# Narrower chunks and halves in the last head pair of a two-layer cross-attention kernel, and one weight split moved between the layers

## The edit

Four things in the last pair and one between the layers. The last pair's transposed probabilities go to four banks, one chunk of 128 context rows each, and each chunk (128x256) is evicted into its high and low parts by itself, where before two 128x512 evictions took two chunks each. Its mix goes to two banks, one half (j) each, and each half is evicted into its parts by itself, the first while the second is multiplied. ScalarE makes pair 15's value biases ahead of the high part of pair 15's mix, where before they stood behind it. Three fillers fewer are issued around pair 16 (one of two at place 0, both at place 2). And the split of block 13's key and query weights moves from behind layer 1's last step (ScalarE) and from behind the layer norm's reciprocal root (GpSimd) to within layer 1's last step and ahead of that root.

```diff
-START_FILL, QUERY_FILL, G_FILL, KEY_FILL = 11, 4, 4, (2, 0, 2, 2, 0, 5, 0, 5)
+START_FILL, QUERY_FILL, G_FILL, KEY_FILL = 11, 4, 4, (1, 0, 0, 2, 0, 5, 0, 5)
...
+        qT_bank = q_bank[:, 0:2 * QN].rearrange("p (h q) -> p h q", h=2)
...
+        last_pT = (pT_ps[:, 0], scores_ps[:, 1, 0:2 * QN].rearrange("p (h q) -> p h q", h=2), qT_bank, pT_ps[:, 2])
+        last_cmix = (cmix_ps[:, 0], g_ps[:, 0])
...
@@ gpsimd @@
                 else:
-                    split_lo(n0 - 1 + AHEAD[0], 0)
                     bias_products_of(n0)
...
                 if l + 1 == LAYERS:
                     split_lo(DOWN_BLOCK, 1)
+                else:
+                    split_lo(n0 + PAIRS - 1 + AHEAD[0], 0)
                 ln_rstd(l + 1)
@@ scalar @@
+            def last_probsT_hi():
+                act.wait_ge(c_done, LAST - 1)
+                for c in range(TC):
+                    act.wait_ge(t_done, 2 * LAST + c + 1)
+                    nc.scalar.activation(probsT[:, HI, c], last_pT[c], ACT.Copy).then_inc(t_hi, 1)
...
+            def last_cmix_hi():
+                for j in range(DC):
+                    act.wait_ge(c_done, LAST + j)
+                    nc.scalar.activation(last_cmS[:, HI, j], last_cmix[j], ACT.Copy).then_inc(c_hi, 1)
...
                         value_biases(n - 1)
+                    if n == LAST:
+                        cmix_hi(n - 1)
...
-                        probsT_hi(n)
+                        probsT_hi(n) if n < LAST else last_probsT_hi()
...
                     if n == LAST:
-                        cmix_hi(n)
+                        last_cmix_hi()
                         value_biases(n)
...
-                    if a < PAIRS and n < LAST:
+                    if l + 1 < LAYERS and a == PAIRS - 1:
+                        split_hi(n + AHEAD[0], 0)
+                    if a < PAIRS and n < LAST - 1:
                         cmix_hi(n)
                 if l + 1 < LAYERS:
-                    for half in range(2):
-                        split_hi(n0 + PAIRS - 1 + AHEAD[half], half)
+                    split_hi(n0 + PAIRS - 1 + AHEAD[1], 1)
@@ vector @@
+            def last_probsT_lo(c):
+                dve.wait_ge(t_hi, 2 * LAST + c + 1)
+                nc.vector.tensor_tensor(probsT[:, LO, c], last_pT[c], probsT[:, HI, c].bitcast(F32), ALU.subtract).then_inc(t_lo, 1)
...
+            def last_cmix_lo():
+                for j in range(DC):
+                    dve.wait_ge(c_hi, LAST + j)
+                    nc.vector.tensor_tensor(last_cmS[:, LO, j], last_cmix[j], last_cmS[:, HI, j].bitcast(F32), ALU.subtract).then_inc(c_lo, 1)
@@ tensor @@
+            def last_transposes():
+                pe.wait_ge(t_lo, 2 * LAST)
+                pe.wait_ge(v_add_done, LAST - 1)
+                for c in range(TC):
+                    if c == TC - 1:
+                        pe.wait_ge(x_added, LAST - 1)
+                    for h in range(2):
+                        if c == 0:
+                            pe.wait_ge(probs_ready, 2 * LAST - 1 + h)
+                        ins = nc.tensor.transpose(last_pT[c][:, h], probs[:, h, c * P:(c + 1) * P], ident[:])
+                    ins.then_inc(t_done, 1)
...
+            def last_mix():
+                pe.wait_ge(c_lo, LAST - 1)
+                for j in range(DC):
+                    for part, ready, context_parts in ((HI, t_hi, (LO, HI)), (LO, t_lo, (HI,))):
+                        for c in range(TC):
+                            if j == 0:
+                                pe.wait_ge(ready, 2 * LAST + c + 1)
+                            for s in context_parts:
+                                ins = nc.tensor.matmul(last_cmix[j], cS[:, s, c, j * P:(j + 1) * P], probsT[:, part, c],
+                                                       start=(c == 0 and (part, s) == (HI, LO)), stop=(c == TC - 1 and part == LO))
+                    ins.then_inc(c_done, 1)
...
-                pe.wait_ge(c_lo, n)
+                pe.wait_ge(c_lo, n if n < LAST else LAST + 1)
```

More of the change, by code:

```diff
@@ L914, in _ @@
                             shift_of(n + 1, h)
-                    if a < PAIRS:
+                    if n == LAST:
+                        for c in range(TC):
+                            last_probsT_lo(c)
+                    elif a < PAIRS:
                         for j in range(2):
@@ L922, in _ @@
                     if n == LAST:
-                        cmix_lo(n)
+                        last_cmix_lo()
                     if 1 <= a:
@@ L1145, in residual @@
                 pe.wait_ge(x_added, min(n, LAST - 1))
-                pe.wait_ge(t_lo, 2 * n + 2 if n < LAST - 1 else 2 * LAST + 2)
+                pe.wait_ge(t_lo, 2 * n + 2 if n < LAST - 1 else 2 * LAST + TC)
                 nc.tensor.matmul(out_ps, ident[:], x[:], start=True, stop=False)
@@ L1153, in attention_out @@
                 pe.wait_ge(x_added, min(n, LAST - 1))
-                pe.wait_ge(t_lo, 2 * n + 2 if layer_of(n)[1] == PAIRS - 1 else 2 * n + 4)
+                pe.wait_ge(t_lo, 2 * LAST + TC if n >= LAST - 1 else 2 * n + 2 if layer_of(n)[1] == PAIRS - 1 else 2 * n + 4)
                 pe.wait_ge(x_hi, n)
@@ L1196, in up_biases @@
                 pe.wait_ge(d_up_bias, 16)
-                pe.wait_ge(c_lo, UP_BLOCK - 1)
+                pe.wait_ge(c_lo, LAST + 1)
                 for i in range(UP_CHUNKS):
@@ L1254, in _ @@
                     if a < PAIRS:
-                        transposes(n)
+                        transposes(n) if n < LAST else last_transposes()
                     if a == 0:
@@ L1271, in _ @@
                     if a < PAIRS:
-                        mix_context(n, (lambda: query_transposes(n + 2)) if a == 0 else None)
+                        mix_context(n, (lambda: query_transposes(n + 2)) if a == 0 else None) if n < LAST else last_mix()
                         spread_transposes(n)
```

## The computation

```python
def _cross_attention(q_in, kv_in, wq, bq, wk, bk, wv, bv, wo, bo, bias_k, bias_v):
    qh = (q_in @ wq + bq).reshape(b, q_len, H, K)            # H = 16, K = 128
    kh = (kv_in @ wk + bk).reshape(b, t, H, K)               # t = 512
    vh = (kv_in @ wv + bv).reshape(b, t, H, K)
    kh = jnp.concatenate([kh, jnp.broadcast_to(bias_k, (b, 1, H, K))], axis=1)
    vh = jnp.concatenate([vh, jnp.broadcast_to(bias_v, (b, 1, H, K))], axis=1)
    weights = jax.nn.softmax(jnp.einsum('bqhk,bthk->bhqt', qh, kh) / jnp.sqrt(K), axis=-1)
    ctx = jnp.einsum('bhqt,bthk->bqhk', weights, vh).reshape(b, q_len, H * K)
    return ctx @ wo + bo

x = x + cross_attention(layer_norm(x), ctx, ...)             # layer 1
x = x + cross_attention(layer_norm(x), ctx, ...)             # layer 2
h = layer_norm(x)
x = x + gelu(h @ w_fc1 + b_fc1) @ w_fc2 + b_fc2
```

## Where the time went without the edit

| what | value |
|---|---|
| time, median of 3 (lowest, highest) | 215.17 us (214.76, 215.34) |
| time of the profiled execution | 215.3 us |
| its span, slowest core (all cores) | 213.7 us (212.9 to 213.7) |
| TensorE matmul busy | 205.7 us, 96% of the span |
| VectorE / ScalarE / GpSimd busy | 163.0 / 143.1 / 129.7 us |
| chain that ended last: TensorE, DMA, VectorE, ScalarE | 85%, 6%, 2%, 2% |
| granted TensorE clock, mean of each core | 0.998 to 1.000 |
| layer 1's last attention product to layer 2's first query product | 114.08 to 120.33 us |
| layer 2's last attention product to the first MLP product | 198.43 to 203.65 us |

### Its profile

The page is one execution under the profiler, slowest core; times in us unless marked ns, Lnnn a source line. Parts: engine busy times, 40 slices in busy tenths (PEclk is TensorE's granted clock), DMA queues, the critical chain, the costliest instruction groups (busy, mean ns, idle before and its releaser), DMA issues.

```text
span 213.7 us, 5465 instructions; the slowest of 8 cores (212.9 to 213.7 us)
## 1 busy us (share of the span) xinstructions
PE 205.7 (96%) x1391; PEld 184.5 (86%) x1391; DVE 163.0 (76%) x384; ACT 143.1 (67%) x305; POOL 129.7 (61%) x199
## 2 busy tenths in 40 slices
PE   6999999999999999999999999999999999989994
PEld 5767778899899999999898688899998999979884
DVE  1399869889999696888836688899999968774442
ACT  3477378688888584877747556589888768664440
POOL 1019459769989575738921793358898767529100
PEclk9999999999999999999999999999999999999999
DMA  5993899884658634363300047845553071100000
GB/s 79 282 332 97 206 271 305 220 216 156 144 155 206 158 111 143 102 134 116 100 3 0 0 64 221 239 124 150 140 131 100 0 192 47 64 2 0 3 0 25
DMA packets 11756, 26.91 MB, mean 126 GB/s; under 512 B 1456, under 2 KB 6336, under 8 KB 11728
## 3 DMA queue, kind: packets, MB, share of 16 engines
q1 hardware_dynamic: 11728, 26.57, 46.2%
HBM read 26.42 MB, written 0.15 MB: 124 GB/s over the span
## 4 chain that ended last, share of the span: by engine, by line
PE 85%; DMA 6%; issue 2%; DVE 2%; ACT 2%; POOL 1%; SPq 0%; DVEq 0%; ACTq 0%; POOLq 0%
PE cmix_ps L1115 22%; PE scores_ps L985 16%; PE g_ps L985 8%; PE pT_ps L1090 7%; PE x_ps L1126 7%; PE q_bank L985 7%; PE pT_ps L985 5%; DMA raw_kq<-weights 4%; PE cmix_ps L985 2%; DMA raw_kq<-first_weights 2%; PE q_bank L1011 2%; PE pT_ps L1098 2%; PE q_bank L1204 2%; PE pT_ps L1327 1%; PE x_ps L985 1%
## 5 line engine op out<-in xcount | busy, mean ns | idle before, releaser
L369 POOL TENSOR_TENSOR w_kq_parts<-raw_kq,w_kq_parts 128x256 fp32r<-128x256 f32 x64 | 47.2, 769 | 19.6 <-ACT w_kq_parts L462 18.7
L369 POOL TENSOR_TENSOR w_vo_parts<-raw_vo,w_vo_parts 128x256 fp32r<-128x256 f32 x72 | 50.9, 738 | 11.1 <-ACT w_vo_parts L462 11.0
L1115 PE MATMUL cmix_ps<-probsT,c_parts 128*128 128x256 f32 x384 | 49.8, 285 | 0.4 <-ACT probsT L505 0.4
L1115 PEld LDWEIGHTS cmix_ps<-probsT,c_parts 128*128 128x128 f32 x384 | 47.5, 191 | 0.9 <-issue 0.6
L490 ACT ACTIVATE cT_raw<-scores_ps,softmax_stats 128x512 f32<-128x512 f32 x33 | 22.7, 690 | 8.6 <-DVE softmax_stats L731 7.7
L722 DVE TENSOR_REDUCE softmax_stats<-scores_ps 128x1 f32<-128x512 f32 x33 | 22.5, 682 | 2.8 <-PE scores_ps L985 2.7
L755 DVE TENSOR_TENSOR probsT<-pT_ps,probsT 128x512 fp32r<-128x512 f32 (+1 forms) x34 | 21.2, 665 | 2.1 <-ACT probsT L505 1.7
L505 ACT ACTIVATE probsT<-pT_ps 128x512 fp32r<-128x512 f32 (+1 forms) x34 | 18.0, 583 | 6.7 <-PE pT_ps L1090 6.3
L747 DVE TENSOR_SCALAR cT_raw<-cT_raw,softmax_stats 128x512 f32<-128x512 f32 x32 | 19.2, 635 | 1.7
L462 ACT ACTIVATE w_vo_parts<-raw_vo 128x1024 fp32r<-128x1024 f32 x18 | 18.9, 1057 | 0.0
L462 ACT ACTIVATE w_kq_parts<-raw_kq 128x1024 fp32r<-128x1024 f32 x17 | 18.1, 1062 | 1.2 <-PE q_bank L985 0.6
(11 more groups left out here) (173 smaller groups left out, 405.8 us busy)
## 6 DMA issues: line engine op xcount, KB each, us to landing
raw_vo<-weights SPq DMA_DIRECT2D x19, 512.0 KB, 5.4
raw_kq<-weights SPq DMA_DIRECT2D x18, 512.0 KB, 7.0
pair_rows_sb<-query_rows SPq DMA_DIRECT2D x16, 128.0 KB, 4.7
pair_rows_sb<-key_shift_rows SPq DMA_DIRECT2D x16, 128.0 KB, 5.8
raw_kq<-first_weights SPq DMA_DIRECT2D x2, 256.0 KB, 5.0
cT_raw<-cT SPq DMA_DIRECT2D x1, 512.0 KB, 7.2
c_raw<-c_rows SPq DMA_DIRECT2D x1, 512.0 KB, 9.7
pair_rows_sb<-up_bias_row SPq DMA_DIRECT2D x1, 512.0 KB, 6.2
```

The costliest lines, as they stand in the source:

```text
L369: ins = nc.gpsimd.tensor_tensor(wS[half][:, s, LO, at], raw[half][:, n % RAW_SLOTS, at], wS[half][:, s, HI, at].bitcast(F32), ALU.subtract)
L1115: ins = nc.tensor.matmul(cmix_ps[:, j], cS[:, s, c, j * P:(j + 1) * P], probsT[:, part, c], start=(c == 0 and (part, s) == (HI, LO)), stop ...
```

## Expected

TensorE was taken to bound the kernel (96% of the span), waiting on evictions where the change acts. 215.17 - 1.15 (last pair) - 0.25 (between the layers) = 213.77, predicted as 213.8 us, range 213.1 to 214.9.

## Measured

Change in run time: -0.74%.

The changed kernel takes 213.67 us (213.49 to 213.73, 4 runs) against 215.12 us (214.76 to 215.34, 4 runs) before: 1.45 us less, a ratio of 0.9926 with a 95% interval of 0.9896 to 0.9955. The slowest core's span fell from 213.7 to 212.2 us, at a granted TensorE clock of 0.998 to 1.000 on every core in both profiles, so the clock plays no part.

A forecast was written before the change was run, and what follows sets the result against it.

The forecast's parts named there:

- 1.15 us gained in the last pair: Layer 2's last pair: value product 1.3 us earlier, less 0.1 to 0.2 us given back downstream; gain 1.15 us.
- 0.25 us between the layers: Between the layers: the fifth key weights' split moves before the norm, TensorE's 0.26 us wait goes; about 0.25 us stays.
- The value biases first, so that the transposes start 0.35 us earlier: Last pair's transposes: value biases no longer stand behind the previous pair's 0.60 us eviction; start about 0.35 us earlier than 189.41.
- The mix starts at 190.2 and ends at 193.4: Last pair's mix: released by one 128x256 chunk, previous pair's low part ending about 190.1; start 190.2 for 190.90, end 193.4.
- The second half needs two 0.4 us steps, and the value product starts 1.3 us earlier: After the last mix: first half hidden, second needs two 0.4 us steps and handovers; last value product about 194.5, not 195.83.
- VectorE's two sums in series give back 0.1 to 0.2 us: Downstream of the last value product: VectorE has both pairs' sums in series, which gives back 0.1 to 0.2 us.
- Between the layers the 0.26 us wait for the keys' weights goes, and about 0.25 us stays: TensorE's wait for the keys until 121.06 goes; hardly a gap afterwards, so about 0.25 us stays.
- What would have made it slower: ScalarE's narrow evictions, weight splits and halves queue, mix stalls, earlier split delays layer 1: 0.8 us, 216.0; slower 0.05.

## Review

### Why the prediction was right, and where its sum was not

The forecast was 213.8 us, from 1.15 us gained in the last pair and 0.25 us between the layers. Measured were 213.67 us: 0.91 us in the last pair and 0.57 us between the layers. The total held because one term was too large by 0.24 us and the other too small by 0.32 us; that the two misses cancelled was luck.

The main cause of the gain is that, behind the last head pair, the chain from probabilities to MLP product is made of narrower steps in a better order. The kernel with that part alone has the full 0.91 us from pair 15's transposes to the first MLP product (20.71 to 19.80 us) and took 214.42 us against 215.21. Taken back one at a time in the changed kernel, the chunk evictions lengthen that distance by 0.38 us (the kernel took 214.14 us), ScalarE's order by 0.24 us (214.07 us) and the halves by 0.23 us (213.79 us); that adds up to 0.85 of the 0.91. Below, times in this part of the kernel are counted from the start of pair 15's transposes.

The three fillers that were left out (one ahead of pair 16's transposes, two between the last two value products) were not put back in a run. In the kernel before they cost nothing by the trace: TensorE still waited for the value biases behind the first ones, and the two others were issued at 195.17, 1.00 us after the product ahead of them started, and take 0.23 us each, while the last value product started at 195.83. In the changed kernel the product ahead starts at 192.90, so by the same distances (an estimate) two fillers would hold the last value product until 192.90 + 1.00 + 0.46 = 194.36 instead of 194.08. Some 0.3 us of what chunks, order and halves gain at this product therefore hangs on leaving these two out.

**The value biases first, so that the transposes start 0.35 us earlier.** The mechanism held, the size was 0.26 us: transposes of pair 16 at 6.21 us, before at 6.47. ScalarE has two things to do there, 0.8 us of biases and a 0.6 us eviction, and TensorE waits for the biases alone.

**The mix starts at 190.2 and ends at 193.4.** This is the step that was mis-sized: on the time of the kernel before, without the 0.61 us by which pair 15 was already earlier, it started at 190.43 and ended at 193.54. I had it wait for pair 15's low part, done at 190.1, with hardly a handover. In the trace that low part ends at 189.57 and the mix starts at 189.82; the profile names the first chunk, which was done at 189.45, but of the two the low part came last. The handover from an eviction to the matmul that needs it took 0.25 us here, and 0.25 us from the biases' end at 188.29 to the transposes at 188.54. It isn't always so long: with ScalarE's old order the mix started 0.14 us after the first chunk was done, and with the mix evicted whole the value product started 0.14 us after the low part. Why they differ is not shown. Start of the mix: 0.47 us gained, forecast 0.70. The Trainium skill, PSUM — Partial Sum Buffer, section "PSUM bank collisions raise a hardware error", says that two engines must not access one bank at a time in the same partitions. By that rule a chunk that is evicted by itself, while the next are written, needs a bank of its own, so four in all; no run here puts it to the test.

**The second half needs two 0.4 us steps, and the value product starts 1.3 us earlier.** The steps were right, 0.38 and 0.42 us, and the product starts 1.15 us after the mix's last matmul. Since the mix ended later, the gain at this point was 1.14 us.

**VectorE's two sums in series give back 0.1 to 0.2 us.** It was 0.23 us. With the mix evicted whole the value product came 0.48 us later, yet VectorE began pair 16's first sum only 0.18 us later, since in the changed kernel it is still at pair 15's low part until 195.73:

```profile
195.31 0.42 DVE L803 TENSOR_TENSOR mixS<-x_ps,mixS 128x256 fp32r<-128x256 f32 x1 [0.17 <-DVE x_ps L798]
195.32 1.06 PE L1015 MATMUL pT_ps<-w_vo_parts,mixS 128*128 128x256 f32 x6
195.65 0.41 DVE L793 TENSOR_TENSOR c_raw<-scores_ps,cT_raw 128x256 f32<-128x256 f32 x1
```

**Between the layers the 0.26 us wait for the keys' weights goes, and about 0.25 us stays.** The wait went and all of it stayed, but the gain was 0.57 us on the slowest cores (0.53 us in the mean of all eight): the term was too small, because the delay was read off as the named idle time and because there was a second one. The profile puts the 0.26 us down to a VectorE eviction of keys that ended at 120.79. With the split moved the keys start at 120.47, before that eviction is over (120.62), so it isn't what they wait for; the weights were, done at 120.77. The last two of the six query matmuls ahead of the keys, before and, looked at by themselves, in the changed kernel:

```profile
120.33 0.47 PE L985 MATMUL q_bank<-w_kq_parts,xT_parts 128*128 128x256 f32 x2 [0.20 <-DVE xT_parts L808]
```

```profile
120.16 0.47 PE L1015 MATMUL q_bank<-w_kq_parts,xT_parts 128*128 128x256 f32 x2
```

From their start to the keys pass 0.73 us before (120.33 to 121.06) and 0.31 us in the changed kernel (120.16 to 120.47). So the wait for the weights cost 0.42 us, not 0.26: the 0.47 us recorded for these two matmuls are 0.16 us longer than the distance at which the next work can start, and that part of the wait shows as busy time. The other 0.14 us is ahead of these two matmuls, which need VectorE's low part of layer 2's first queries: they start 0.77 us into the product in the changed kernel and 0.91 us before, in both 0.14 us after that low part is done. That is where the profile shows a wait of 0.20 us before and none after.

With the split in its old place VectorE's 128x256 subtraction took 0.57 and 0.56 us in two kernels; in all six kernels that have it elsewhere it took 0.42 to 0.43 us, as it did in the kernel before at its two other places, with GpSimd idle. GpSimd's pieces show the other side: the third ran from 119.16 to 119.91, VectorE started at 119.62, and GpSimd's fourth took 0.92 us for 0.75:

```profile
119.16 0.75 POOL L369 TENSOR_TENSOR w_kq_parts<-raw_kq,w_kq_parts 128x256 fp32r<-128x256 f32 x1
```

```profile
119.85 0.92 POOL L369 TENSOR_TENSOR w_kq_parts<-raw_kq,w_kq_parts 128x256 fp32r<-128x256 f32 x1
```

So each held the other up, as the traces have it: VectorE lost the 0.14 us, and the fourth piece, on which the keys waited, was late by 0.17 us. The Trainium skill, SBUF — State Buffer, section "Who interferes with whom", says that a VectorE instruction with two SBUF inputs contends with a GpSimd instruction that reads SBUF; both are such here, and these durations agree. The trial that should have shown it alone, four extra GpSimd operations in the old place, did not: each waited for the one before, VectorE's operation lay across the gap between two of them and took 0.42 us, and the kernel took 213.56 us. That contention makes the 0.14 us, and 0.17 of the 0.42 us, is therefore read from the traces and not isolated.

**What would have made it slower** was ScalarE falling behind with four narrow evictions, two weight splits and the halves. The evictions followed each other every 0.27 us, and the mix hardly stalled: its first half took 1.67 us, its second 1.60. The two splits held up the first half of the mix, whose matmuls ended at 191.49 and whose eviction started at 192.03; that cost nothing, as the second half's matmuls ran until 192.93. The split moved into layer 1 ran on ScalarE at 105.72, beside pair 8's mix, ahead of an eviction at 108.08 that still waited for TensorE.

### What to carry to other kernels

At the end of a pipeline, where no other work covers an eviction, split it and hand each piece on; but follow the gain to the next engine, since 0.48 us at one product had become 0.23 us two products later. Where TensorE has no gap behind a stage, a wait removed early reaches the end in full: with the split alone moved, the 0.56 us gained between the layers was still there at the first MLP product, some 80 us later. When a background job is moved off a stretch, add up all waits of that stretch, also those put down to engines that the job does not feed, and price each by the distance between starts with and without it: an idle time of 0.26 us stood for a delay of 0.42.

### What the runs showed of the hardware

A VectorE subtraction with both inputs in SBUF took 0.57 us for 0.43 when GpSimd subtractions ran beside it without a gap, and the GpSimd operation that started within it took 0.92 us for 0.75, in two kernels alike (0.56 and 0.92 in the other). The records have VectorE beside the GpSimd operation that was already running for 0.29 us, and beside the next for 0.34 us; so neither was held up for as long as they overlapped. With a gap of 0.14 us between the GpSimd operations VectorE lost nothing over 0.28 us of overlap, and GpSimd 0.07 us over 0.21. ScalarE's evictions of 128x256 took 0.38 to 0.40 us each but followed one another every 0.27 us, so four of them kept it 1.2 us for the 1.1 us of two 128x512 ones: narrow pieces were nearly free there.
